# Expert stage: the rows of a slot tile are gathered two tiles ahead of their products, before the scatter, and the combine weight passes through a second buffer

**Trace summary.** The page is one execution under the profiler, slowest core; times in us unless marked ns, Lnnn a source line. Parts: engine busy times, 40 slices in busy tenths (PEclk is TensorE's granted clock), DMA queues, the critical chain, the costliest instruction groups (busy, mean ns, idle before and its releaser), DMA issues.

```text
span 1037.1 us, 14215 instructions
## 1 busy us (share of the span) xinstructions
PE 929.8 (90%) x4201; PEld 723.2 (70%) x4202; DVE 471.1 (45%) x796; ACT 366.3 (35%) x663; POOL 261.1 (25%) x283
## 2 busy tenths in 40 slices
PE   3989999996719999989989989989989998999994
PEld 3756767674517888768868868768868877888883
DVE  5648978786776221451351451621351244226311
ACT  3455554523203222432432442522432253226221
POOL 4034545363231211211211211211211112113111
PEclk9989989997858999999999999999999999999997
DMA  7020121212626211351351361621261235212121
GB/s 289 30 93 0 72 91 51 71 51 77 238 95 253 30 31 30 107 186 30 95 199 28 90 206 26 219 80 22 69 233 20 41 101 182 36 25 30 31 30 20
DMA packets 27824, 93.65 MB, mean 90 GB/s; under 512 B 5408, under 2 KB 5408, under 8 KB 21024
## 3 DMA queue, kind: packets, MB, share of 16 engines
q1 hardware_dynamic: 18528, 72.03, 19.1%
q0 software_dynamic: 8560, 20.35, 10.5%
q10 hardware_dynamic: 720, 1.07, 0.3%
HBM read 74.76 MB, written 18.68 MB: 90 GB/s over the span
## 4 chain that ended last, share of the span: by engine, by line
PE 61%; DMA 16%; issue 9%; DVE 5%; POOL 4%; ACT 2%; POOLq 0%; SPq 0%; DVEq 0%; ACTq 0%
PE bank L245 53%; DMA xg<-h_rows,g_idx 8%; DMA out_rows<-y_sb,s_idx 7%; PE bank L1270 2%; PE bank L1257 2%; DMA xs<-in_x 2%; POOL s_idx L840 1%; PE bank L1143 1%; DVE rden L388 1%; DVE xr L408 1%; ACT y_sb L1045 1%; PE bank L1097 1%; PE bank L1109 1%; PE bank L1130 1%; PE bank L1061 1%
## 5 line engine op out<-in xcount | busy, mean ns | idle before, releaser
L245 PE MATMUL bank<-g_hi,gt_hi 128*128 128x512 f32 x592 | 237.7, 402 | 1.6 <-DVE gt_lo L656 1.6
L245 PE MATMUL bank<-g_hi,gt_lo 128*128 128x512 f32 x592 | 234.7, 396 | 0.0
L245 PE MATMUL bank<-g_lo,gt_hi 128*128 128x512 f32 x592 | 234.5, 396 | 0.0
L686 DVE TENSOR_TENSOR hid<-silu,bank 128x256 f32<-128x256 f32 x148 | 61.5, 420 | 316.6 <-ACT silu L1026 316.5
L1026 ACT ACTIVATE silu<-bank 128x256 f32<-128x256 f32 x148 | 56.7, 383 | 253.2 <-PE bank L245 253.2
L245 PEld LDWEIGHTS bank<-g_hi,gt_hi 128*128 128x128 f32 x592 | 111.7, 189 | 27.6 <-issue 2.0
L245 PEld LDWEIGHTS bank<-g_hi,gt_lo 128*128 128x128 f32 x592 | 111.5, 188 | 27.2
L245 PE MATMUL bank<-dn_hi,hd_hi 128*128 128x512 f32 x296 | 130.2, 440 | 0.0
L245 PEld LDWEIGHTS bank<-g_lo,gt_hi 128*128 128x128 f32 x592 | 111.8, 189 | 25.8
L245 PE MATMUL bank<-dn_lo,hd_hi 128*128 128x512 f32 x296 | 120.0, 405 | 0.0
L245 PE MATMUL bank<-dn_hi,hd_lo 128*128 128x512 f32 x296 | 119.2, 403 | 0.0
(11 more groups left out here) (215 smaller groups left out, 1317.4 us busy)
## 6 DMA issues: line engine op xcount, KB each, us to landing
raw<-in_w_exp SPq DMA_DIRECT2D x48, 1024.0 KB, 6.4
raw<-in_w_attn SPq DMA_DIRECT2D x4, 1024.0 KB, 13.6
xs<-in_x SPq DMA_DIRECT2D x4, 1024.0 KB, 6.5
xr<-in_x SPq DMA_DIRECT2D x4, 1024.0 KB, 5.9
out_rows<-xr SPq DMA_DIRECT2D x16, 256.0 KB, 2.0
h_rows<-dh SPq DMA_DIRECT2D x16, 256.0 KB, 2.1
rows<-in_b_rows ACTq DMA_DIRECT2D x1, 1024.0 KB, 13.3
c_raw<-in_ctx_t SPq DMA_DIRECT2D x1, 640.0 KB, 4.2
```

The costliest lines, as they stand in the source:

```text
L245: mm = eng.matmul(psum, a(k), b(k), start=(first and k == 0 and j == 0), stop=(last and k == n - 1 and j == 2))
L686: dve.tensor_tensor(hid[:, p, :], silu[:, p, :], bank[p][:, 256:512], ALU.mult).then_inc(hid_done, 1)
```

**Old kernel.**

| | before |
|---|---|
| time, median of 3 executions | 1033.14 us |
| lowest and highest | 1032.68, 1034.61 us |
| span of the profiled execution | 1037.1 us |
| mean granted TensorE clock in it | 0.947 of full speed |
| TensorE busy with matmuls (PE) | 929.8 us, 90% |
| weight loads of TensorE (PEld) | 723.2 us, 70% |
| VectorE (DVE), ScalarE (ACT), GpSimd (POOL) busy | 471.1, 366.3, 261.1 us |
| DMA traffic | 93.65 MB, mean 90 GB/s |
| gather of a tile's rows, issue to landing, min/median/max | 3.3, 3.4, 7.4 us |
| scatter of a tile's rows, issue to landing, min/median/max | 4.7, 4.9, 7.5 us |

**Computes.**

```python
x = x + tanh(g_xattn) * layernorm_gamma_beta(scale * attention(layernorm(x), ctx, mask))
h = layernorm(x)                                     # 2048 tokens x 512
top_v, top_i = top_k(softmax(h @ gate_weight.T), 2)  # 8 experts, 2 per token
top_v = top_v / top_v.sum(-1)
for e in range(8):                                   # gu: 2048 x 512, dp: 512 x 1024
    gate, up = split(h @ gu[e].T, 2)
    moe += combine_w[:, e, None] * ((silu(gate) * up) @ dp[e].T)
x = x + tanh(g_ffn) * moe
```

**Patch.** The gather of tile g+2 is issued in iteration g, before the scatter of tile g, as soon as TensorE has transposed the rows of tile g+1 and ScalarE has copied their weight; tiles 0 and 1 are gathered ahead of the loop. Before, iteration g gathered tile g+1. The buffer `xg` stays single. ScalarE copies a tile's weight from `xg` into `w_nxt` behind the copy `gt_hi`, and from `w_nxt` into `w_cur` after the scaled copy `y_sb`. The copy of the scatter's indices no longer waits for `y_sb`; the scatter does. The slot tables have two more columns (42, before 40).

```diff
--- before.py
+++ after.py
@@ -31,7 +31,7 @@
 IC = I // P
 MAXT = TOK * TOPK // P + E - 1
 V_ORDER = (3, 0, 1, 2)
-SLOTT = MAXT + 1
+SLOTT = MAXT + 3
 EPS = 1e-5
 INV_SCALE = float(HD) ** -0.5
 CLIP = 50.0 / INV_SCALE
@@ -64,6 +64,7 @@
         tg = sb("tg", [P, 3])
         slot_idx = sb("slot_idx", [P, SLOTT], I32)
         w_cur = sb("w_cur", [P, 1])
+        w_nxt = sb("w_nxt", [P, 1])
         tile_tab = sb("tile_tab", [P, SLOTT, 4], I32)
         n_tiles = sb("n_tiles", [P, 4], I32)
 
@@ -226,7 +227,8 @@
         h_tr, h_ev, lg_mm, lg_done = (sem(n) for n in ("h_transposed", "h_evacuated", "logits_product", "logits_done"))
         x1_store, h_store, pad_store = sem("x1_stored"), sem("h_stored"), sem("pad_rows_stored")
         rt, rt_pool, rt_act, rt_pe = (sem(n) for n in ("routing_vector", "routing_pool", "routing_act", "routing_product"))
-        slots, cw_ready, cw_store, w_next = sem("slots_ready"), sem("combine_weights_ready"), sem("combine_weights_stored"), sem("slot_weights_copied")
+        slots, cw_ready, cw_store = sem("slots_ready"), sem("combine_weights_ready"), sem("combine_weights_stored")
+        w_next, w_moved = sem("slot_weights_taken"), sem("slot_weights_moved")
         tables = sem("tables_ready")
         raw_in = [sem(f"raw_piece{p}_loaded") for p in range(GU + DH)]
         gu_hi, gu_split, dn_h, dn_split = (sem(n) for n in ("gu_hi_done", "gu_split_done", "down_hi_done", "down_split_done"))
@@ -823,23 +825,30 @@
             pool.tensor_copy(g_idx[:, :], slot_idx[:, 0:1]).then_inc(idx_0, 1)
             pool.wait_ge(idx_0, 1)
             gather()
+            pool.wait_ge(gt_tr, 1)
+            pool.wait_ge(w_next, 1)
+            pool.wait_ge(gath, 16)
+            pool.tensor_copy(g_idx[:, :], slot_idx[:, 1:2]).then_inc(idx_g, 1)
+            pool.wait_ge(idx_g, 1)
+            gather()
+            pool.sem_inc(idx_s, 1)
             pool.wait_ge(tables, 1)
             used = pool.value_load(n_tiles[0:1, 0:1], min_val=1, max_val=MAXT)
             with pool.Fori(0, used) as g:
 
-                pool.wait_ge(gath, g * 16 + 16)
+                pool.wait_ge(gath, g * 16 + 32)
                 plain(pool)
-                pool.wait_ge(gt_tr, g + 1)
-                pool.wait_ge(w_next, g + 1)
-                pool.tensor_copy(g_idx[:, :], slot_idx[:, bass.ds(g + 1, 1)]).then_inc(idx_g, 1)
+                pool.wait_ge(gt_tr, g + 2)
+                pool.wait_ge(w_next, g + 2)
+                pool.tensor_copy(g_idx[:, :], slot_idx[:, bass.ds(g + 2, 1)]).then_inc(idx_g, 1)
                 plain(pool)
-                pool.wait_ge(idx_g, g + 1)
+                pool.wait_ge(idx_g, g + 2)
                 gather()
                 plain(pool)
-                pool.wait_ge(y_ready, g + 2)
                 pool.tensor_copy(s_idx[:, :], slot_idx[:, bass.ds(g, 1)]).then_inc(idx_s, 1)
                 plain(pool)
-                pool.wait_ge(idx_s, g + 1)
+                pool.wait_ge(idx_s, g + 2)
+                pool.wait_ge(y_ready, g + 2)
                 pool.indirect_dma_start(out=out[:, :],
                                         out_offset=bass.IndirectOffsetOnAxis(ap=s_idx[:, 0:1], axis=0),
                                         in_=y_sb[:, :], in_offset=None,
@@ -847,7 +856,7 @@
 
                 pool.wait_ge(scat, g * 16 + 16)
                 pool.sem_inc(y_free, 1)
-            pool.wait_ge(gath, used * 16 + 16)
+            pool.wait_ge(gath, used * 16 + 32)
             pool.wait_ge(x1_store, 16 * (NT + TT))
 
         @block.scalar
@@ -996,7 +1005,9 @@
             act.wait_ge(tables, 1)
             act.wait_ge(gt_tr, 1)
             act.activation(gt_hi[:, :, :].rearrange("p k n -> p (k n)"), bank[6][:, :], ACT.Copy).then_inc(gt_h, 1)
-            act.activation(w_cur[:, :], xg[:, H:H + 1], ACT.Copy).then_inc(w_next, 1)
+            act.activation(w_nxt[:, :], xg[:, H:H + 1], ACT.Copy).then_inc(w_next, 1)
+            act.wait_ge(w_next, 1)
+            act.activation(w_cur[:, :], w_nxt[:, :], ACT.Copy).then_inc(w_moved, 1)
             used = act.value_load(n_tiles[0:1, 0:1], min_val=1, max_val=MAXT)
             act.preload_act_table(ACT.Silu)
             with act.Fori(0, used) as g:
@@ -1036,16 +1047,19 @@
                 hidden_hi(GU - 1)
                 act.wait_ge(gt_tr, g + 2)
                 act.activation(gt_hi[:, :, :].rearrange("p k n -> p (k n)"), bank[6][:, :], ACT.Copy).then_inc(gt_h, 1)
+                act.wait_ge(w_moved, g + 1)
+                act.activation(w_nxt[:, :], xg[:, bass.ds(expert + last + H, 1)], ACT.Copy).then_inc(w_next, 1)
                 with act.If(last):
                     next_hi(3)
 
                 act.wait_ge(y_mm, g + 1)
                 act.wait_ge(y_free, g + 1)
-                act.wait_ge(w_next, g + 1)
+                act.wait_ge(w_moved, g + 1)
                 act.activation(y_sb[:, :], bank[7][:, :], ACT.Copy, scale=w_cur[:, 0:1]).then_inc(y_ready, 1)
 
                 act.wait_ge(y_ready, g + 2)
-                act.activation(w_cur[:, :], xg[:, bass.ds(expert + last + H, 1)], ACT.Copy).then_inc(w_next, 1)
+                act.wait_ge(w_next, g + 2)
+                act.activation(w_cur[:, :], w_nxt[:, :], ACT.Copy).then_inc(w_moved, 1)
 
         @block.tensor
         def _(pe):
```

**Forecast.** TensorE was taken to bound the expert stage; 1033.1 us less 35.8 us lost in waits and slow clock, plus 1 us given back, made 998 us, with a range from 994 to 1008 us.

**Effect.** Faster: a run takes 3.3% less time than it did.

| | before | after |
|---|---|---|
| time, median | 1033.88 us (4 executions) | 999.57 us (4 executions) |
| lowest and highest | 1032.68, 1037.04 us | 997.90, 1003.46 us |
| ratio, with 95% interval | | 0.9665, 0.9631 to 0.9699 |
| profiled execution: time, span | span 1037.1 us | 1003.46 us, span 1001.7 us |
| mean granted TensorE clock | 0.947 | 0.955 |

The changed kernel is faster by 3.35%, or 34.3 us. First TensorE's waits in the changed kernel from 300 us to the end (us in total, times, longest). The wait for a gather that is left is the one for tile 0; the 12 waits of the earlier trace rows are gone.

A forecast was written before the change was run, and what follows sets the result against it.

The forecast's parts named there:

- 36 undisturbed ones: Expert stage: 36 tile periods of 18.11 us make 652.0 us against 687.8 us taken, so 35.8 us are lost.
- the starting point: Time of the kernel before, 1033.1 us, from which the forecast sum goes out.
- 24.0 us of waits: TensorE in the expert loop: 12 waits for a gather, its only waits there, all expected to go.
- the other 12 us: TensorE in the expert loop: rest of the 35.8 us lost, put down to a lower clock behind the stalls.
- about 8 us of slack: Gather started a period ahead: left over even at 7.3 us landing, with 2 to 3 us index copy and issue before.
- 0 to 2 us at the end: Behind the last tile: given back once because the scatter may queue behind the gather.
- some tenths for wider slot tables: Slot tables: their greater width costs some tenths of a us.
- 1 us in the sum: Forecast sum: 1 us added for what is given back, the queued last scatter and wider slot tables.
- The rival: GpSimd's queue: gather and scatter delay each other every tile, round near 20 us, about 1065 us; chance of slower 0.03.
- the loading of weights: Expert loop: while weights load, gather takes 7.29 us, scatter 7.54 us; the chain no longer fits its 15 us.

**Why the prediction was right.**

**The main cause.** Before the change, GpSimd issued the gather of the next tile only when the scatter of the tile before had landed. Beside the weights' traffic and VectorE's weight splits this chain of two transfers was longer than the 15 us that TensorE gives it, so TensorE waited twice at each of six changes of expert. At the seventh, where no weights are loaded, it did not wait. The change takes the gather from behind that landing; then no wait was left, and the 36 tile periods took 651.6 us instead of 687.8 us. With all of the change in place and the gather alone put back behind the landing, the 12 waits came back and the kernel took 1030.5 us, a ratio to the kernel before of 0.9949 (0.9926 to 0.9972) against 0.9665 (0.9631 to 0.9699) for the change. With the gather behind the scatter's issue but not behind its landing, there was no wait and the kernel took 1001.3 us, 0.9677 (0.9637 to 0.9717).

**The size.** The prediction compared the 36 tile periods of the expert stage (687.8 us) with 36 undisturbed ones (652.0 us) and took the difference, 35.8 us, as what there is to win. The measured gain of the periods is 36.2 us: the changed kernel's periods are 18.10 us each, 651.6 us together. The forecast was 998 us, the median 999.6 us. Half of that gap lies in the starting point: the forecast went out from 1033.1 us for the kernel before, whose median with one execution more is 1033.9 us. The step itself was forecast as 34.8 us and measured as 34.3 us.

**Waits and clock.** The prediction counted 24.0 us of waits and put the other 12 us down to a slow clock behind the stalls, without a row for it. The trace bears most of it out. At one change of expert three periods were late by 1.04, 3.19 and 1.79 us; the first two hold the waits, the third holds none, but starts with 3.3 us at a granted clock of 0.53 right after TensorE had stood idle for about 3 us. Over all six changes the periods behind the stalls are late by 10.4 us. The periods with a wait are late by 25.4 us, more than the 24.0 us that the list of waits has: behind each first wait the transposition itself takes 0.66 us instead of 0.44, 1.3 us in six. So of the 12 us 10.4 are the slow clock, and the rest is no clock effect that the trace shows. The waits of 1 us were followed by no slow clock. The Trainium skill, TensorE: Matmul & The Clock Gate, section Part 1: The HAM clock gate, has TensorE at 1.2 GHz after idleness and back at 2.4 GHz after sustained work, with a transition point that varies with the phase. The trace agrees in the two levels. With the gather put back behind the scatter's landing, stalls of 2.5, 2.5 and 2.9 us were followed by a slow clock and stalls of 1.5, 2.6 and 2.9 us were not, so stalls of one size do not always cost the same.

**Slack.** The prediction gave the gather about 8 us of slack at its longest landing. It has 8 us: issued 2.4 us behind one transposition, landed at most 7.6 us later, needed 18.1 us behind it.

**What it expected to give back.** It allowed 0 to 2 us at the end for a scatter queued behind a gather, and some tenths for wider slot tables. The end became 0.4 us shorter, since the index copy no longer stands in it, and a GpSimd product over the wider table took 3.36 instead of 3.31 us. Of this 1 us in the sum almost nothing was there.

**The rival.** The prediction's strongest way to a slower kernel, gathers and scatters that hold each other up in one queue in every tile (about 1065 us), did not come: gathers landed in 3.2/3.4/7.6 us (min/median/max) against 3.3/3.4/7.4 before, scatters in 4.7/4.9/7.2 against 4.7/4.9/7.5. Single transfers did get slower in two variants that issue one shortly behind the other, up to 11.2 us for a scatter (without the second weight buffer) and 8.6 us for a gather (behind the scatter's issue), while weights were loaded and split; the medians stayed at 4.9 and 3.7 us or less, and TensorE waited for none.

**What it left out.** It named the loading of weights as the reason why the chain no longer fits. That is one of two. With the loads cut to 16 of 2048 columns the waits vanished and no landing took over 5.0 us. But with whole loads and VectorE's splits cut to 64 columns, only 3.0 us of waits were left (the loads also started 2 us earlier there, whose share is not known). The splits act on GpSimd's own part: a gather instruction of 1.02 us takes 2.5 us beside them, a one-column index copy of 0.19 us takes 2.1 us, also at the change of expert that loads nothing. Beside waits of 1.0 and 3.0 us these 1.5 and 1.9 us are no small part. This made a later price for a part of the change wrong: 20 to 25 us were expected from making the scatter's index copy early in the kernel before, and it brought a ratio of 0.9965 (0.9924 to 1.0005). The scatter left 2.2 us earlier, straight into a split, and took up to 9.9 us to land instead of 7.5. The Trainium skill, SBUF — State Buffer, section SBUF: two separate sides, says that a VectorE instruction with two inputs in SBUF keeps out a GpSimd instruction that reads SBUF for its whole length. The index copy agrees with it: it began at 760.16 us beside two splits in a row that ended at 762.23 us, and ended at 762.27 us.

**Parts that bring little or nothing here.** Without the second weight buffer, with the gather started behind the scaled copy, no wait came back (1002.6 us, 0.9707, 0.9642 to 0.9772); that kernel's end is 2.7 us longer. All parts of the change together, but for the gather's place, brought the 0.5% that the kernel with the gather put back shows (0.3 to 0.7% by its interval).

**What to carry to other kernels.**

Where a loop on one engine waits for one transfer to land before it issues the next, look at whether the next really depends on it: here the place of one wait was worth 3%, and the order of the two issues nothing that can be measured in the time, only slack (8 us against 0.6 us at the tightest). The price is read by comparing the sum of the disturbed periods with as many undisturbed ones, not from the list of waits alone, since a slow clock behind a stall stands in no such list. Before shortening a step of a chain, look at what runs on the other engines at the time to which its successor will move: the step after it may grow by what was saved.

**What the runs showed of the hardware.**

- GpSimd's instructions got longer beside VectorE's subtraction of two SBUF tensors (128 x 2048, 2.29 us): gathers from 1.02 to 2.5 us in the kernel before and up to 2.88 us in others, scatters from 1.60 to 2.87 us and at the longest 3.03 us, a one-column copy from 0.19 to 2.12 us, at the longest 2.33 us. With the subtractions cut to 64 columns (0.23 us) no gather beside them took over 1.04 us and no such copy over 0.19 us.
- A gather of 128 rows landed in 3.4 us alone, in at most 5.0 us beside such splits, and in up to 7.4 us with 1 MB weight loads besides (7.6 us in the changed kernel).
- A stall of TensorE of about 1 us left the granted clock at 1.00. Six stalls of 2.8 to 3.3 us in the kernel before were each followed by a stretch at 0.51 to 0.66, which cost 1.6 to 1.8 us; of six stalls of 1.5 to 2.9 us, in the changed kernel with the gather put back behind the scatter's landing, three were.
